# Graph network, node stage: ScalarE normalises the last tile of every odd group

### Which function is being tuned?

```python
def _layernorm(x, axis=-1, eps=1e-05):
    m = jnp.mean(x, axis=axis, keepdims=True)
    v = jnp.var(x, axis=axis, keepdims=True)
    return (x - m) / jnp.sqrt(v + eps)

h = jnp.maximum(_layernorm(x, axis=-1), 0.0)
# layer 0
transf = nodes @ W_node + b_node                 # nodes is h
edg = edges @ W_edge + b_edge
msgs = norm * jax.nn.relu(transf[senders] + edg)
agg = jax.ops.segment_sum(msgs, receivers, num_segments=n)
...                                              # layer 1 follows
```

### What does the change do?

On odd groups GpSimd's loop stops after three tiles; ScalarE writes the fourth, as an Identity activation with scale `rs` and bias `nb`, in its own step at lag 3, between the square root of lag 1 and the copies of lag 6 and 4. A new semaphore `n_h2` counts these tiles, and each reader of `n_h` waits for it too.

```diff
@@ SyncE, load_nodes
                     need(sp, S["n_h"], g - 7)
+                    need(sp, S["n_h2"], (g - 7) // 2)
...
             sp.wait_ge(S["n_h"], GROUPS)
+            sp.wait_ge(S["n_h2"], GROUPS // 2)
@@ GpSimd
-                for j in range(T):
+                for j in range(T - g % 2):
                     ins = G.tensor_scalar(h[:, slot, j, :], xb[:, g % 8, j, :], rs[:, slot, j:j + 1],
                                           nb[:, slot, j:j + 1], ALU.mult, ALU.add)
                 ins.then_inc(S["n_h"], 1)
@@ VectorE, node_step
                     need(dve, S["n_h"], m - 3)
+                    need(dve, S["n_h2"], (m - 3) // 2)
@@ TensorE, node_step, g = grp(i, u, 3)
                     pe.wait_ge(S["n_h"], g + 1)
+                    need(pe, S["n_h2"], (g + 1) // 2)
@@ ScalarE, node_step
+                g = grp(i, u, 3)
+                if g and g[0] % 2:
+                    g, slot, r = g
+
+                    act.wait_ge(S["n_coef"], g + 1)
+                    need(act, S["n_tp"], g - 3)
+                    A(h[:, slot, T - 1, :], xb[:, eighth(u, 3), T - 1, :], ACT.Identity,
+                      bias=nb[:, slot, T - 1:T], scale=rs[:, slot, T - 1:T]).then_inc(S["n_h2"], 1)
                 g = grp(i, u, 6)
```

More of the change, by code:

```diff
@@ L194, in gnn_kernel @@
         names = """consts_in idx_in order_in started_rdy chosen_rdy rel_psum rel_used bias_rdy setup ones_rdy a_psum a_rdy order_chain wide_rdy runs_in runs_rdy runs_psum idx_rdy bad_psum flag_rdy tables_rdy deg_sum deg_sqrt
-            hot_rdy sign_rdy clamp_rdy sign_hot clamp_hot hist_done x_in0 x_in1 x_in2 x_in3 n_bn n_stats n_sd n_rs n_coef n_h n_tp n_hT n_mm
+            hot_rdy sign_rdy clamp_rdy sign_hot clamp_hot hist_done x_in0 x_in1 x_in2 x_in3 n_bn n_stats n_sd n_rs n_coef n_h n_h2 n_tp n_hT n_mm
             n_evac n_col t0_out0 t0_out1 t0_out2 t0_out3
```

### What did one profiled run look like?

How to read it: one execution, slowest core, us unless ns; L and a number is a source line. 1 busy time by engine, 2 the same in 40 slices (tenths; PEclk the granted TensorE clock), 3 DMA queues, 4 the chain that set the end, 5 groups by cost and what they waited for, 6 DMA issues and landing times.

```text
span 1365.5 us, 35309 instructions
## 1 busy us (share of the span) xinstructions
PE 1202.1 (88%) x8474; PEld 988.2 (72%) x8474; DVE 1155.4 (85%) x4633; ACT 992.0 (73%) x3437; POOL 1003.3 (73%) x1229
## 2 busy tenths in 40 slices
PE   6895999996999888888989981899999999999997
PEld 3444777774777666666666761899998989998997
DVE  8998888765999989989899985488888888888897
ACT  6883666662788888888888874477777777776776
POOL 4875999986777777777777762777777777777771
PEclk9997999998999999999999996899999999999999
DMA  4003898875999999999999994265555555555653
GB/s 133 1 1 110 275 281 267 269 235 181 290 309 314 315 316 307 320 310 316 309 315 304 309 288 156 54 161 149 164 156 161 157 159 154 162 161 147 161 162 107
DMA packets 267868, 288.27 MB, mean 211 GB/s; under 512 B 27228, under 2 KB 179655, under 8 KB 267659
## 3 DMA queue, kind: packets, MB, share of 16 engines
q1 hardware_dynamic: 148490, 131.12, 32.3%
q10 hardware_dynamic: 94080, 102.99, 21.7%
q0 software_dynamic: 25088, 51.63, 15.4%
HBM read 182.66 MB, written 102.96 MB: 209 GB/s over the span
## 4 chain that ended last, share of the span: by engine, by line
PE 31%; POOL 30%; issue 14%; DVE 11%; DMA 10%; ACT 2%; ACTq 0%; DVEq 0%; SPq 0%; POOLq 0%
POOL gath L621 19%; PE bank L1137 13%; PE bank L1172 11%; DMA gath<-table,src_use 7%; POOL ring L621 6%; POOL h L641 5%; DVE gath L287 4%; DMA ring<-table,src_use 2%; DVE low_hot L281 2%; PE bank L1250 2%; PE bank L1109 2%; PE bank L1252 2%; PE bank L1132 1%; DVE pick L929 1%; DVE v L981 1%
## 5 line engine op out<-in xcount | busy, mean ns | idle before, releaser
L1172 PEld LDWEIGHTS bank<-ring,pick 128*128 128x128 f32 x3344 | 408.6, 197 | 116.6 <-issue 115.4
L621 POOL DMA_INDIRECT ring<-table,src_use x392 | 375.0, 957 | 150.9 <-issue 139.9
L621 POOL DMA_INDIRECT gath<-table,src_use x392 | 379.0, 967 | 129.5 <-issue 111.9
L1172 PE MATMUL bank<-ring,pick 128*128 x3344 | 430.2, 284 | 48.8 <-DMA ring<-table,src_use 27.9
L929 DVE TENSOR_TENSOR pick<-bank,rel 128x512 f32<-128x512 f32 x418 | 267.9, 686 | 112.0 <-PE bank L1172 85.2
L1398 ACT ACTIVATE agg<-bank,scales 128x128 f32<-128x128 f32 x392 | 111.7, 368 | 136.5 <-PE bank L1172 135.8
L641 POOL TENSOR_SCALAR h<-xb,rs,nb 128x128 f32<-128x128 f32 x392 | 178.2, 469 | 24.8 <-DVE nb L857 23.2
L1338 ACT ACTIVATE q<-ya,scales 128x128 f32<-128x128 f32 x392 | 125.3, 390 | 73.9 <-DVE scales L961 65.3
L1370 ACT ACTIVATE h<-x,bi,sc 128x128 f32<-128x128 f32 x392 | 161.4, 494 | 0.6 <-ACT h L1370 0.5
L1137 PE MATMUL bank<-w,hT 128*128 128x128 f32 x784 | 156.9, 282 | 5.0 <-DVE x L1017 3.5
L1201 PE MATMUL bank<-gath,ident 128*128 128x512 f32 x196 | 108.5, 636 | 51.3 <-DMA gath<-table,src_use 51.2
(11 more groups left out here) (135 smaller groups left out, 2071.4 us busy)
## 6 DMA issues: line engine op xcount, KB each, us to landing
xb<-in_x SPq DMA_DIRECT2D x196, 256.0 KB, 4.8
table<-ya ACTq DMA_DIRECT2D x98, 258.0 KB, 4.2
ya<-table SPq DMA_DIRECT2D x98, 258.0 KB, 4.5
edge<-in_edgeT SPq DMA_DIRECT2D x98, 256.0 KB
x_dram<-x ACTq DMA_DIRECT2D x98, 256.0 KB
table<-h ACTq DMA_DIRECT2D x98, 256.0 KB
xb<-x_dram SPq DMA_DIRECT2D x98, 256.0 KB
out<-x ACTq DMA_DIRECT2D x98, 256.0 KB
```

The source lines that it names most:

```text
L621: pool.indirect_dma_start(out=dst, out_offset=None, in_=table, in_offset=bass.IndirectOffsetOnAxis(ap=col, axis=0)).then_inc(landed, 16)
L1172: return mm(sums_out(layer, par, j), pick[:, par, k * T + j, :], ring_flat[:, k * w:][:, bass.ds(place[j], w)], start=k == 0 and j % in_ba ...
```

### What were the times without the change?

| | us |
|---|---|
| median of 3 runs (lowest, highest) | 1364.5 (1361.48, 1366.86) |
| the profiled execution, and its span in the trace | 1367.3, 1365.5 |
| first and last start of GpSimd's normalisation (line 641) | 114.5, 303.3 |
| busy in the span: TensorE, VectorE, GpSimd, ScalarE | 1202.1, 1155.4, 1003.3, 992.0 |

### Did it help?

New time over old: 1.0050, so close to no change.

The changed kernel takes 1370.3 us, the median of 7 runs (1366.57 to 1372.2), against 1362.81 us for the kernel before (7 runs, 1360.46 to 1366.86). The ratio is 1.0050, with a 95% interval of 1.0034 to 1.0067: slower by 4.6 to 9.1 us.

A forecast was written before the change was run, and what follows sets the result against it. The prediction took TensorE to be nearly saturated in the node stage. 49 new waits, 7 to 15 us, less up to 5 us of vanished waits for GpSimd, gave about 7 us net: 1371.5 us, within 1361 to 1383.

The forecast's parts named there:

- What bounds the node stage: Node stage: TensorE nearly saturated, having waited for GpSimd only 3.8 us in 145 us; both need about 1.84 us a group.
- The main cause of the slowdown: ScalarE's new tile, behind the square root in the step of its transposes, makes TensorE wait in every odd group, 49 times.
- The size of the wait: TensorE's new wait in each odd group: some 0.3 us, half if small operations follow closer than their durations; 7 to 15 us.
- The prediction's own times: TensorE's transposes in an odd group would start at about 250.05 to 250.15 instead of 249.78.
- The largest is the square root: ScalarE takes the next square root at 249.26, done at 249.56, and the new tile follows, to about 249.97.
- the 0.41: ScalarE's time for one new tile, 161.4/392 = 0.41 us, needed 49 times.
- The 0.08 to 0.18 us from the tile's end to the transposes: Weight load and signal ahead of TensorE's transposes: from the tile's end at about 249.97 to a start at 250.05 to 250.15.
- What it gave back: GpSimd needing 3.5 tiles a group, 1.61 us, gives back little more than TensorE's waits, about 5 us over 98 groups.
- The other side: ScalarE's square root runs early enough that the tile is always ready, TensorE no longer waits for GpSimd: about 1359.5 us.

### Why was the prediction right?

The forecast was 1371.5 us, slower by about 7 us net; measured were 1370.3 us and, by the ratio, 4.6 to 9.1 us more.

**What bounds the node stage.** The prediction took TensorE, not GpSimd, for the engine without slack, although both needed 1.84 us a group, because TensorE had hardly waited for GpSimd. That held. With GpSimd spared one tile in eight, which nobody else made, and nothing else changed, the stage's undisturbed steps stayed at 1.84 us and the kernel took 1362.45 us, 0.14% less than before (interval 0.02% to 0.26%). Had GpSimd bound the stage, 47 tiles of 0.45 us, 21 us, would have gone. That the 1.84 us are TensorE's own work is read from the trace, where its instructions stand without a gap; no run took work from TensorE to prove it.

**The main cause of the slowdown.** ScalarE made the new tile in the same step in which TensorE transposes it, behind its two copies of the step before and a square root, and so it came too late. In the trace of the changed kernel the tile ends at 251.01, TensorE's weight loads idle 0.15 us and start 0.07 us after it, and a pair of steps takes 3.87 us instead of 3.68: over 49 pairs up to 9.3 us. Three runs beside the changed kernel's 1370.3 us settle it: with the tile made one step earlier, by the same engine, the steps went back to 1.84 us and the kernel to 1364.14 us, the time of before (ratio 1.0002); with the tile at its place but written to a scratch tile for which TensorE does not wait, 1363.57 us; and with the tile put off by a further 0.20 us, the odd step grew from 2.00 to 2.20 us and the kernel took 1377.78 us. The first of these keeps every new semaphore wait, so the waits as instructions are not the cause either. So the work on ScalarE costs nothing that can be measured, to within about 0.2%, and its place in the order makes the loss.

**The size of the wait.** The prediction put it between 0.15 and 0.3 us for each odd group, the small value if operations follow each other closer than their durations. They do, and the measured growth of a pair, 0.19 us, lies near that end. The prediction's own times, transposes at 250.05 to 250.15 instead of 249.78, meant 0.27 to 0.37 us, and three of their terms were off. The largest is the square root. It was let start 1.32 us after the transposes (247.94 to 249.26), but in that step it had waited for VectorE's aggregation, which ended at 248.88 + 0.34 = 249.22:

```profile
248.88 0.34 DVE L853 BATCH_NORM_AGGREGATE mv<-bnst 128x2 f32<-128x6 f32 x4
```

In more than half of the steps before (278.76 to 279.97 is one), and in the changed kernel (249.12 to 250.33), it starts 1.21 to 1.22 us after them, 0.11 us sooner. Second, the new tile starts 0.20 us after the square root and not after its whole 0.30 us. Third, in the other direction, the tile lasts 0.48 us, not the 0.41 taken from a group's busy time divided by its count, in which overlapping pieces are counted once; the same row gives 494 ns for one. The 0.08 to 0.18 us from the tile's end to the transposes stood on no row; 0.10 us was measured (251.01 to 251.11). The measured terms make the odd step: 1.21 + 0.20 + 0.48 + 0.10 = 1.99 us. The Trainium skill, "Perfetto Trace Analysis", section "Optimizing Scalar/DVE Operations", says that a part of the profiled latency of an operation overlaps with the next instruction; the 0.20 us start to start at 0.30 us of duration agree.

**What it gave back.** Up to 5 us of TensorE's waits were expected to vanish, worked out from the 3.8 us in the row of the transposes' matmuls alone; the row of their weight loads had 5.5 us in the same stretch. The transposes of the whole stage ran from 116.4 to 305.3 us before and from 115.8 to 309.9 us after, 5.2 us longer, while the slower pairs alone make 49 x 0.19 = 9.3 us. So about 4 us of irregular delays went in this pair of traces. How much of that is GpSimd's relief stays open: the relief alone gained 0.3 to 3.5 us, and with the tile written to the scratch tile, where GpSimd makes all four as before, the transposes ran from 116.5 to 302.6 us, 2.8 us shorter than before without any relief. That the net loss came so close to the forecast 7 us is therefore in part luck.

One of these delays can be followed, and it does not begin with GpSimd's load. Before:

```profile
L641 POOL TENSOR_SCALAR h<-xb,rs,nb x392: 437/444/2236, 114.5 to 303.3; 128x128 f32<-128x128 f32 x196
...
216.28 2.01 DVE L814 TENSOR_TENSOR_SCAN aT<-agg,ones 98x895 f32<-98x895 f32 x1
...
219.49 0.42 PEld L1109 LDWEIGHTS bank<-ident,h 128*128 128x128 f32 x4 [1.53 <-POOL h L641]
```

After:

```profile
218.02 0.60 PE L1113 MATMUL bank<-ident,h 128*128 128x128 f32 x4
...
219.05 2.01 DVE L816 TENSOR_TENSOR_SCAN aT<-agg,ones 98x895 f32<-98x895 f32 x1
...
220.02 0.63 PE L1113 MATMUL bank<-ident,h 128*128 128x128 f32 x4
...
221.89 0.60 PE L1113 MATMUL bank<-ident,h 128*128 128x128 f32 x4
```

The first row gives the shortest, median and longest GpSimd tile in ns. The longest, 2.2 us from 216.32, runs beside VectorE's one scan, and TensorE's transposes come 3.35 us after the last ones, at 219.49. With GpSimd's relief alone the step at the scan still took 2.90 us (215.23 to 218.13). In the changed kernel the steps there are the usual 2.00 and 1.87 us, probably because GpSimd, with less work than a step is long, had got ahead; that reason is argued, not shown.

**The other side.** The strongest way to the other side was a tile that is always ready in time, with about 1359.5 us. The run with the tile one step earlier is that case, and took 1364.14 us, with an interval for the ratio of 0.9983 to 1.0020. Even without the late tile the change would not have gained measurably.

### What carries over to other kernels?

When work moves to another engine, look up the place it gets in that engine's program order, not only whether the engine has time: here the same 49 tiles cost nothing measurable one step ahead of their reader and 0.5% in the reader's own step. Of two engines that both seemed to fill their step, the one that was hardly seen to wait set the pace here, and relieving the other gained at most some of the waits it was blamed for; part of those began at a third engine. Before a start time is taken from a row for a sum, look up what released it: here the square root of the chosen step had waited for VectorE. An idle piece of the same length in every second step is a pointer to an order or a distance in the pipeline: the Trainium skill, "Perfetto Trace Analysis", section "Optimization Strategy", reads a gap that repeats as a possible lack of buffers, but here the 0.15 us went away with the number of `h` buffers unchanged, by starting the tile a step earlier.

### What did the runs show of the hardware?

The square roots stand directly ahead of Identity activations on the same engine, and no pause shows between the two functions: the tile started 0.20 us after the square root, with 0.0 us of idle time before it over 37 tiles. A 128x128 copy on ScalarE lasted 0.29 us and held back the next operation by only 0.20 us. A GpSimd tile of 128x128 that ran beside VectorE's scan of 2.01 us lasted 2.2 us, where the median is 0.44 us (216.32 to 218.54 in the kernel before, 214.97 to 217.19 with GpSimd's relief alone); what holds it up no run here shows. TensorE's granted clock in the stage, 140 to 285 us, read 1.00, the upper of its two levels, 2.4 GHz, in the traces of the kernel before, the changed one and all four experiments, so no part of the difference there is the clock's.
